# Gate products of a mixture-of-experts combine, moved from GpSimd to ScalarE inside a scan stage

## The chip, the cores and the metric

The kernel runs on one core of a Trainium2 chip. The metric is the device time of one execution, in microseconds (us), from the first to the last instruction and the launch around them; lower is better. The engines are PE (TensorE), DVE (VectorE), ACT (ScalarE), POOL (GpSimd) and SP (SyncE, which issues DMAs).

## The reference, cut to what matters

A two-layer network on an input of 16 sequences of 256 tokens with 128 features. Layer 0 adds to the input a bidirectional Mamba block with an FFT branch, and a mixture of 8 experts of which each token takes two. Layer 1 is a delta-rule attention and an FP4 feed-forward layer. The change touches the end of the mixture:

```
y = einsum('ecf,efh->ech', h1, W2) + b2          # experts' rows
out = zeros_like(x).at[tok].add(y * gate[..., None])
```

The kernel computes this per token: the two rows that its experts made are gathered, each is multiplied by its gate, and the two are added.

## The kernel before, in words

Stages run one after another: input norm, routing, experts, the scan stage (`mamba_fft`), the combine, layer 1. By the time the scan stage begins, the experts' rows lie in DRAM (`rows_scratch`) and the gates in SBUF (`gate`, two per token). The scan stage lasts from about 0.36 to 1.61 ms of the span and does two things side by side: the Mamba and FFT branch of layer 0, and, on GpSimd in its spare time, the weighing of the experts' rows.

It makes 8 **turns** (two sequences each) of 16 **units** (a direction r, a group of four states g, a half of the channels c). For unit `un`:

- ACT `decays` (L500): four exponentials in two pairs (e = 2un and 2un+1) into `dA` in PSUM. There are two buffers, so a pair waits for the scan two back.
- DVE `drive` (L714): `h` = `brow` x `dx`, 128x2048, both inputs in SBUF; then two `scan`s (L721) of `dA` and `h`; for even units `halve` (L727) adds halves of the product.
- POOL `weigh` (L402): two products of `h` with `crow`. That of unit un runs after `drive` of the next unit or the one after (odd `un`: after the `halve` of un-1).
- PE `total` (L651): sums `h` into `psY`, two units later.

Around this, in an order fixed by sorted due times on each engine: PE **jobs** for the next direction or sequence pair (DW the convolved input, DT, BC, DE, OUT, GZ), each evicted by ACT before PE may start the next, since they share the one bank `psG`; and the 14 **FFT stages** (`fft`, L617, L619), which share the bank `psF` in the same way. Each engine runs its list in order, so a wait holds all that stands behind it.

Two chains cross early in every turn but the first. (1) ACT evicts job DW1+1 (L463), takes square roots of the turn before (L526, needed by DVE L740), computes decays 6 and 7, evicts DT (L465); PE then does BC and the third FFT stage; ACT evicts that (L511) and takes a last square root (L530), for which DVE waits at L748. (2) ACT's DE evictions, L479 and L481 make `delta`, and decays 10 and 11 come right after them.

The experts' part has four steps per turn (n = 0 to 3, t = 4i + n). After `weigh` of unit 4n POOL copies two index columns (L408) and issues two indirect gathers into `chosen` (L412). After `weigh` of unit 4n + 2 it multiplies by the gates (L418), adds the two rows (L420) and issues a store (L422). At unit 6 the residual (L386) follows on POOL, and behind it SP stores x1 and loads `xtok` and the next `xnp`.

Of the kernel before, what the change touches and what calls it, by code (L numbers as in the profile page):

```python
# [7 lines left out]
ALU = mybir.AluOpType  # L8
ACT = mybir.ActivationFunctionType
# [5 lines left out]
P = 128  # L15
B, L, DM = 16, 256, 128
# [173 lines left out]
def mamba_fft(nc, x, xn_dram, xnT_dram, x1_dram, bc_dram, consts,  # L190
# [16 lines left out]
    with ExitStack() as ctx:  # L207
# [10 lines left out]
        chosen, index = sb("chosen", [P, 2, DM]), sb("index", [P, 2, 1], I32)  # L218
# [29 lines left out]
        index_ready, gathered, moe_step, moe_stored = sem("index_ready"), sem("gathered"), sem("moe_step"), sem("moe_stored")  # L248
# [13 lines left out]
        def fcb(o): return small_s[:, 92 + o:93 + o]  # L262
# [8 lines left out]
        def seq(i, j):  # L271

            return j - DW0 if isinstance(i, int) and i < 0 else i * JOBS + 6 + j
# [3 lines left out]
        n, limits = 0, np.cumsum(FFT_STEPS)  # L277
# [9 lines left out]
        with nc.Block() as block:  # L287
            def waiter(eng):
                def wait(semaphore, n):
                    if not (isinstance(n, int) and n <= 0):  # L290
                        eng.wait_ge(semaphore, n)
                return wait

            def turns(eng, turn):
                turn(0, False, True)
                with eng.Fori(1, NPAIR - 1) as i:
                    turn(i, True, True)
                turn(NPAIR - 1, True, False)
# [74 lines left out]
            @block.gpsimd  # L373
            def _(pool):
                wait = waiter(pool)
                pool.memset(G[:, :, :, 0:2], 0.0)
                pool.memset(G[:, :, :, 2 + L:], 0.0)
                pool.memset(xnp[:, :, 0:3], 0.0)
                pool.memset(xnp[:, :, 3 + L:], 0.0)
                pool.memset(one[:], 1.0).then_inc(pads_zeroed, 1)  # L380

                def residual(i, s):
                    pool.wait_ge(job_evicted, s + 1)
                    pool.wait_ge(xtok_loaded, i * 16 + 16)
                    xt = xtok[:].rearrange("p n d -> p (n d)")
                    pool.tensor_tensor(xt, xt, outs[:], ALU.add).then_inc(res_ready, 1)  # L386

                def weigh(i, un, has_next):

                    r, g, c = un // 8, un // 2 % 4, un % 2  # L390
                    if un - 1 in PRE:
                        pool.wait_ge(pre_done, i * len(PRE) + PRE.index(un - 1) + 1)
                    elif un == 0 and UNITS - 1 in PRE:
                        wait(pre_done, i * len(PRE))
                    elif un < UNITS - 1 or has_next:
                        pool.wait_ge(dbu_done, i * UNITS + un + 2)
                    for k in range(2):
                        pool.wait_ge(scan_done, i * 32 + 2 * un + k + 3)
                        if c == 0 and k == 0:
                            pool.wait_ge(crow_loaded[g % 2], 16 * (i * 4 + 2 * r + g // 2 + 1))  # L400
                        hs = h[:, un % NB, 2 * k:2 * k + 2, :]
                        pool.tensor_tensor(hs, hs, crow[:, g % 2, 2 * k:2 * k + 2, :], ALU.mult).then_inc(hc_done, 1)  # L402

                def experts_sum(i, n):

                    t = i * 4 + n
                    wait(moe_stored, t * 16)
                    pool.tensor_copy(index[:], row_of[:, :, bass.ds(t, 1)]).then_inc(index_ready, 1)  # L408
                    pool.wait_ge(index_ready, 2 * t + 1)
                    pool.sem_inc(index_ready, 1)  # L410
                    for k in range(2):
                        pool.indirect_dma_start(chosen[:, k, :], None, rows_dram,  # L412
                                                bass.IndirectOffsetOnAxis(ap=index[:, k, :], axis=0)).then_inc(gathered, 16)

                def experts_weigh(i, n):
                    t = i * 4 + n
                    pool.wait_ge(gathered, t * 32 + 32)
                    pool.tensor_tensor(chosen[:], chosen[:], gate[:, :, bass.ds(t, 1)].broadcast_to([P, 2, DM]), ALU.mult).then_inc(moe_step, 1)  # L418
                    pool.wait_ge(moe_step, 2 * t + 1)
                    pool.tensor_tensor(chosen[:, 0, :], chosen[:, 0, :], chosen[:, 1, :], ALU.add).then_inc(moe_step, 1)  # L420
                    pool.wait_ge(moe_step, 2 * t + 2)
                    pool.dma_start(moe_dram.rearrange("(t p) d -> t p d", p=P)[bass.ds(t, 1)].rearrange("t p d -> p (t d)"),  # L422
                                   chosen[:, 0, :]).then_inc(moe_stored, 16)

                def turn(i, has_last, has_next):
                    for un in range(UNITS):
                        weigh(i, un, has_next)
                        if un % 4 == 0:
                            experts_sum(i, un // 4)
                        if un % 4 == 2:  # L430
                            experts_weigh(i, un // 4)
                        if un == 6 and has_last:
                            residual(i - 1, seq(i, OUT))

                turns(pool, turn)
                residual(NPAIR - 1, seq(NPAIR - 1, DW0))
                pool.wait_ge(moe_stored, NPAIR * 4 * 16)

            @block.scalar
            def _(act):  # L440
# [48 lines left out]
                def decays(i, e):  # L489
# [10 lines left out]
                        ins = act.activation(dA[:, e % 2, n, :, 1:], dr, ACT.Exp, scale=negA[:, r, k:k + 1])  # L500
                    ins.then_inc(exp_ready, 1)

                def evict_fft(i, j):
                    act.wait_ge(fft_ready, i * FJOBS + j + 1)
                    if j < CV:
                        ins = act.activation(G[:, :, j, 2:2 + L], psF[:].rearrange("p (a k) -> p a k", a=2), ACT.Copy)
                    elif j < S3:
                        k = j - CV
                        if k == 0:
                            wait(z_taken, i)  # L510
                        ins = act.activation(Z[:, k, :, :], psF[:].rearrange("p (s k) -> p s k", s=2), ACT.Identity, bias=fcb(k))  # L511
                        if k == 3:
                            link(ins)
                            ins = act.activation(Z[:], Z[:], ACT.Silu)
                    elif j < S4:
                        k = j - S3
                        ins = act.activation(U[:, k % 2, k // 2, :], psF[:], ACT.Copy)
                    else:
                        ins = act.activation(Z[:, j - S4, :, :], psF[:].rearrange("p (a l) -> p a l", a=2), ACT.Square)
                    ins.then_inc(fft_evicted, 1)  # L520
# [11 lines left out]
                def turn(i, has_last, has_next):  # L532
                    steps_ = [(int(JOB_AT[j]) + 0.62 + JOB_AT[j] % 1 / 20, "job", j) for j in range(JOBS)]
                    steps_ += [(np.ceil(ends[j]) - 0.05 - (np.ceil(ends[j]) - ends[j]) / 5, "fft", j) for j in range(FJOBS)]
                    steps_ += [(e // 2 - 0.7 if e % 2 == 0 else e // 2 - 0.4, "decays", e) for e in range(2, 34)]
                    steps_ += [(at, "finish", k) for k, at in enumerate(END_ACT)]
                    for _, what, j in sorted(steps_):
                        if what == "fft":
                            evict_fft(i, j)
                        elif what == "decays" and j < 32:  # L540
                            decays(i, j)
                        elif what == "decays" and has_next:
                            decays(i + 1, j - 32)
                        elif what == "finish" and has_last:
                            finish(i - 1, j)
                        elif what == "job" and j == OUT:
                            if has_last:
                                evict(i - 1, seq(i, OUT), j)
                            else:
                                act.sem_inc(job_evicted, 1)  # L550
                        elif what == "job" and j < DW0:
                            evict(i, seq(i, j), j)
                        elif what == "job" and has_next:
                            evict(i + 1, seq(i, j), j)
                    act.sem_clear(act_step)
                    steps[0] = 0
# [1630 lines left out]
```

## Time and profile before

| | |
|---|---|
| runs | 2504.86, 2510.69, 2511.11 us; median 2510.69 |
| profiled execution | 2509.76 us, span 2508.0 us, clock 0.915 |
| PE busy | 1988.7 us (79%) |
| DVE busy | 1948.8 us (78%) |
| ACT busy | 1157.5 us (46%) |
| POOL busy | 1097.8 us (44%) |
| L402 POOL | x256, 596.4 us busy |
| L721 DVE | x256, 571.6 us busy |
| L714 DVE | x128, 359.9 us busy |
| L412 POOL | x64, 87.0 us busy |

Busy times are of the whole span. A row of the timeline gives start, length, engine, line, operation, tiles and count; a bracket at its end is the idle time before it and what ended that.

### The profile page before, as it was taken

Reading aid. Unit: us, or ns where it says so; the run is one execution under the profiler, and the core shown is the slowest. Engines: PE = TensorE matmul, PEld = TensorE weight load, DVE = VectorE, ACT = ScalarE, POOL = GpSimd, SP = SyncE. Lnnn points to the kernel's source line nnn. Section 1 sums busy time; section 2 is a strip of 40 time slices with the busy share of each in tenths; the row PEclk is TensorE's granted clock in tenths of the full one; section 3 lists DMA queues with packets and bytes.
Section 4 is the critical chain, followed back from the end, with each engine's and each line's share of the span. In section 5 each row is a group of like instructions: output and inputs, shape, how many; then the busy total and the mean of one; then the engine's idle time right before and its main releaser. Section 6 shows DMA issues by size and latency. Waiting matters only on the chain. (4 is left out here: it accounts for less than half of the span.)

```text
span 2508.0 us, 27126 instructions
## 1 busy us (share of the span) xinstructions
PE 1988.7 (79%) x8841; PEld 1210.8 (48%) x8841; DVE 1948.8 (78%) x1907; ACT 1157.5 (46%) x1991; POOL 1097.8 (44%) x764
## 2 busy tenths in 40 slices
PE   3702959989898898998989897403999999999996
PEld 3302823334343333443334333202887887887886
DVE  6710048999999999999999989387777877877866
ACT  2101445665656655566656554142443443443432
POOL 1064016767667676676776667202013113122120
PEclk7855979999999999999999999755999999999998
DMA  7102322433333333333433323251000000000000
GB/s 261 29 23 61 108 103 97 159 112 119 127 111 130 112 118 131 122 115 111 145 117 119 115 106 123 52 159 50 14 1 22 21 0 21 21 0 21 17 5 13
DMA packets 110375, 206.45 MB, mean 82 GB/s; under 512 B 10504, under 2 KB 87491, under 8 KB 93296
## 3 DMA queue, kind: packets, MB, share of 16 engines
q1 hardware_dynamic: 104432, 196.16, 22.0%
q0 software_dynamic: 5888, 9.61, 1.9%
q8 instruction: 29, 0.48, 0.1%
q14 instruction: 26, 0.21, 0.0%
HBM read 181.98 MB, written 27.26 MB: 83 GB/s over the span
## 5 line engine op out<-in xcount | busy, mean ns | idle before, releaser
L402 POOL TENSOR_TENSOR m_h<-m_h,m_crow 128x1024 f32<-128x1024 f32 x256 | 596.4, 2352 | 360.3 <-DVE m_h L714 274.0
L721 DVE TENSOR_TENSOR_SCAN m_h<-m_dA,m_h 128x1024 f32<-128x1024 f32 x256 | 571.6, 2274 | 45.1 <-ACT m_dA L500 39.4
L500 ACT ACTIVATE m_dA<-m_delta,m_negA 128x510 f32<-128x510 f32 x512 | 325.9, 677 | 138.6 <-DVE m_h L721 137.8
L651 PE MATMUL m_psY<-m_h,mc_ident 128*128 128x512 f32 x768 | 356.8, 601 | 26.7 <-DVE m_h L727 26.4
L714 DVE TENSOR_TENSOR m_h<-m_brow,m_dx 128x2048 f32<-128x2048 f32 x128 | 359.9, 2812 | 7.8 <-PE m_psY L651 7.1
L617 PE MATMUL m_psF<-m_G,mc_wf 128*128 128x512 f32 x640 | 301.0, 613 | 12.4 <-ACT m_Z L511 12.4
L651 PEld LDWEIGHTS m_psY<-m_h,mc_ident 128*128 128x128 f32 x768 | 145.1, 191 | 210.9 <-issue 171.1
L1545 PE MATMUL a_bank<-a_XT,a_M 128*128 128x128 f32 (+1 forms) x1536 | 198.3, 272 | 35.4 <-DVE a_XT L1888 34.6
L617 PEld LDWEIGHTS m_psF<-m_G,mc_wf 128*128 128x128 f32 x640 | 121.4, 195 | 185.5 <-issue 159.9
L1545 PEld LDWEIGHTS a_bank<-a_XT,a_M 128*128 128x128 f32 (+1 forms) x1536 | 172.5, 182 | 55.4 <-DVE a_XT L1888 50.8
L1545 PE MATMUL a_bank<-a_QT,a_X 128*128 128x128 f32 (+1 forms) x1536 | 174.3, 267 | 0.0
L1745 ACT ACTIVATE a_QT<-a_bank 128x256 f32<-128x256 f32 x192 | 74.2, 386 | 213.1 <-PE a_bank L1545 213.1
L1545 PEld LDWEIGHTS a_bank<-a_QT,a_X 128*128 128x128 f32 (+1 forms) x1536 | 165.4, 183 | 3.2 <-ACT a_QT L1745 3.2
L1509 POOL TENSOR_TENSOR a_bd<-a_fm,lc_masks 128x1024 f32<-128x1024 f32 x32 | 76.3, 2412 | 158.6 <-ACT a_fm L1745 158.6
L1888 DVE COPY_PREDICATED a_XT<-lc_levels,a_bank 128x256 f32<-128x256 int32 x192 | 97.0, 537 | 54.7 <-DVEq L1886 19.2
L601 PE MATMUL m_psG<-m_xnp,mc_wk 128*128 128x512 f32 x256 | 124.4, 631 | 18.3 <-DVE m_skip L801 9.0
L1515 POOL TENSOR_TENSOR a_xres<-a_xres,lc_lng 128x512 f32<-128x512 f32 x8 | 10.2, 1270 | 291.1 <-DVE a_xres L1952 291.1
L617 PE MATMUL m_psF<-mc_dft,m_ZF 128*128 128x512 f32 x256 | 120.2, 613 | 1.0
L959 POOL DMA_INDIRECT slots_scratch<-r_xbuf,r_ibuf x64 | 62.6, 979 | 119.8 <-issue 117.3
L601 PE MATMUL m_psG<-m_u,mc_xp 128*64 128x512 f32 (+1 forms) x128 | 70.2, 676 | 42.5 <-ACT m_dt L465 41.8
L412 POOL DMA_INDIRECT m_chosen<-rows_scratch,m_index x64 | 87.0, 1359 | 35.7 <-POOLq L410 26.0
L601 PEld LDWEIGHTS m_psG<-m_xnp,mc_wk 128*128 128x128 f32 x256 | 50.9, 202 | 88.8 <-issue 72.2
(326 smaller groups left out, 3399.7 us busy)
## 6 DMA issues: line engine op xcount, KB each, us to landing
m_brow<-bc_scratch SPq DMA_DIRECT2D x64, 1024.0 KB, 4.9
m_crow<-bc_scratch SPq DMA_DIRECT2D x64, 1024.0 KB, 4.6
cr_convw<-in_convw SPq DMA_DIRECT2D x1, 5120.0 KB, 22.6
e_w<-in_w SPq DMA_DIRECT2D x16, 256.0 KB, 2.8
slots_scratch<-r_zeros SPq DMA_DIRECT2D x1, 2560.0 KB, 8.7
e_xs<-slots_scratch SPq DMA_DIRECT2D x8, 320.0 KB, 4.9
rows_scratch<-e_ys POOLq DMA_DIRECT2D x8, 320.0 KB, 4.7
xrows<-in_x SPq DMA_DIRECT2D x4, 512.0 KB, 5.2
```

The lines of the kernel that those rows point to most:

```text
L402: pool.tensor_tensor(hs, hs, crow[:, g % 2, 2 * k:2 * k + 2, :], ALU.mult).then_inc(hc_done, 1)
L412: pool.indirect_dma_start(chosen[:, k, :], None, rows_dram, bass.IndirectOffsetOnAxis(ap=index[:, k, :], axis=0)).then_inc(gathered, 16)
L500: ins = act.activation(dA[:, e % 2, n, :, 1:], dr, ACT.Exp, scale=negA[:, r, k:k + 1])
L601: mm = pe.matmul(out, lhsT=lhsT, rhs=rhs, start=start, stop=stop)
L617: mm = pe.matmul(psF[:], lhsT=lhsT, rhs=rhs, start=n == 0, stop=n == len(mms) - 1)
L651: mm = pe.matmul(psY[:, c, :], lhsT=ident[:], rhs=turned(h[:, un % NB, n, :]), start=False, stop=un >= 14 and n == last - 1)
L714: dve.tensor_tensor(h[:, un % NB], brow[:, g % 2], dx[:, r, c, :].unsqueeze(1).broadcast_to([P, 4, ROW]), ALU.mult).then_inc(dbu_done, 1)
L721: dve.tensor_tensor_scan(hq, dA[:, k].rearrange("p n s l -> p (n s l)"), hq, 0.0, ALU.mult, ALU.add).then_inc(scan_done, 1)
L1509: ins = pool.tensor_tensor(bd[:, ck, s], rows, own, ALU.mult)
L1545: return pe.matmul(out, lhsT=lhsT, rhs=rhs, start=start, stop=stop, **kw)
L1745: return act.activation(out, in_, ACT.Copy)
L1888: return dve.copy_predicated(cols_h(T, 1 << k, t), mask.bitcast(I32), source)
```

## The change: two scaled copies on ACT

The 128x256 product by the gates (L418) leaves POOL. ACT gets `experts_scale` with two 128x128 copies, each with a scale per partition, behind a wait for both gathers of that step. It stands in ACT's order at 4n + 1.61: n = 0 right after decays 4 and 5 and before the eviction of DW1+1; n = 1 after decays 12 and 13, before the eviction of OUT; n = 2 after decays 20 and 21, before the eviction of DW0+1; n = 3 after decays 28 and 29, before the eviction of FFT stage 8. POOL keeps the index copy, the gathers, the add (which waits for ACT's second copy) and the store, where they were.

```diff
                 def experts_weigh(i, n):
                     t = i * 4 + n
-                    pool.wait_ge(gathered, t * 32 + 32)
-                    pool.tensor_tensor(chosen[:], chosen[:], gate[:, :, bass.ds(t, 1)].broadcast_to([P, 2, DM]), ALU.mult).then_inc(moe_step, 1)
                     pool.wait_ge(moe_step, 2 * t + 1)
                     pool.tensor_tensor(chosen[:, 0, :], chosen[:, 0, :], chosen[:, 1, :], ALU.add).then_inc(moe_step, 1)
...
+                def experts_scale(i, n):
+                    t = i * 4 + n
+                    act.wait_ge(gathered, t * 32 + 32)
+                    act.activation(chosen[:, 0, :], chosen[:, 0, :], ACT.Copy, scale=gate[:, 0, bass.ds(t, 1)])
+                    act.activation(chosen[:, 1, :], chosen[:, 1, :], ACT.Copy, scale=gate[:, 1, bass.ds(t, 1)]).then_inc(moe_step, 1)
...
+                    steps_ += [(4 * n + 2 - 0.39, "moe", n) for n in range(4)]
                     for _, what, j in sorted(steps_):
                         if what == "fft":
                             evict_fft(i, j)
+                        elif what == "moe":
+                            experts_scale(i, j)
```

## Rows read from the trace of the kernel before

**Rows 1.** Busy us of PE, PEld, DVE, ACT, POOL; clock, DMA share, GB/s: one turn.
```profile
677.00:830.00 153.00, 136.66 (x330) 58.42 (x329) 144.66 (x78) 92.21 (x125) 105.53 (x56) 0.98 0.34 123
```
**Rows 2.** Timeline of DVE, units 2 to 5 of the fourth turn.
```profile
837.05 1.19 DVE L740 TENSOR_REDUCE m_stat<-m_V 128x4 f32<-128x1024 f32 x1
...
851.12 0.18 DVE L748 RECIPROCAL m_stat<-m_stat 128x4 f32<-128x4 f32 x1 [1.92 <-ACT m_stat L530]
...
866.60 4.47 DVE L721 TENSOR_TENSOR_SCAN m_h<-m_dA,m_h 128x1024 f32<-128x1024 f32 x2 [2.46 <-ACT m_dA L500]
```
**Rows 3.** Timeline of ACT, same turn, around step 0's new place.
```profile
828.56 1.28 ACT L463 ACT_TABLE_LOAD   x1
830.99 0.69 ACT L463 ACTIVATE m_u<-m_psG,mc_small 128x512 f32<-128x512 f32 x1 [1.14 <-PE m_psG L601]
```
**Rows 4.** Timeline of PE, same turn: job BC.
```profile
839.09 2.82 PE L601 MATMUL m_psG<-m_u,mc_xp 128*32 128x512 f32 x4 [3.70 <-ACT m_dt L465]
```
**Rows 5.** Timeline of POOL, same turn: the second gather of step 0.
```profile
831.70 1.87 POOL L412 DMA_INDIRECT m_chosen<-rows_scratch,m_index  x1 [0.30 <-issue]
```
**Rows 6.** Instructions of the gathered rows' tile, 831 to 833 us: time to landing.
```profile
DMA to landing us min/median/max: 3.3/3.9/4.4
```
**Rows 7.** Groups of instructions by line and shape, the scan stage.
```profile
L500 ACT ACTIVATE m_dA<-m_delta,m_negA 128x510 f32<-128x510 f32 x504 | 320.8, 677 | 136.5 <-DVE m_h L721 135.7
...
L526 ACT ACTIVATE m_V<-m_V,m_stat 128x256 f32<-128x256 f32 x32 | 13.6, 496 | 5.7 <-DVE m_V L735 5.6
```
**Rows 8.** Timeline of ACT, third turn: the operations behind the new places of steps 1 and 3.
```profile
723.22 0.60 ACT L457 ACTIVATE m_outs<-m_psG 128x512 f32<-128x512 f32 x1 [4.11 <-PE m_psG L601]
...
791.90 0.60 ACT L517 ACTIVATE m_U<-m_psF 128x512 f32<-128x512 f32 x1
```
**Rows 9.** Timeline of POOL, third turn: second gather of step 3.
```profile
795.08 0.94 POOL L412 DMA_INDIRECT m_chosen<-rows_scratch,m_index  x1 [0.30 <-issue]
```
**Rows 10.** Instructions of the gathered rows' tile, 794.6 to 796 us: time to landing.
```profile
DMA to landing us min/median/max: 3.3/3.4/3.5
```
**Rows 11.** Timeline of PE, third turn: FFT stage 9; before it, job DW0.
```profile
748.48 3.71 PE L601 MATMUL m_psG<-m_xnp,mc_wk 128*128 128x512 f32 x8 [1.15 <-DMA m_xnp<-xnT_scratch]
...
795.74 3.60 PE L617 MATMUL m_psF<-mc_dft,m_ZF 128*128 128x512 f32 x8
```
**Rows 12.** Instructions of line L418 over the whole span.
```profile
L418 POOL TENSOR_TENSOR m_chosen<-m_chosen,gate x32: 609/2661/2673, 387.0 to 1579.4; 128x256 f32<-128x256 f32 x32
```
**Rows 13.** Timeline of POOL, third turn: step 1 to `weigh` of unit 7.
```profile
734.84 2.66 POOL L418 TENSOR_TENSOR m_chosen<-m_chosen,gate 128x256 f32<-128x256 f32 x1
737.58 1.32 POOL L420 TENSOR_TENSOR m_chosen<-m_chosen 128x128 f32<-128x128 f32 x1
...
740.18 1.29 POOL L386 TENSOR_TENSOR m_xtok<-m_xtok,m_outs 128x512 f32<-128x512 f32 x1
741.40 4.67 POOL L402 TENSOR_TENSOR m_h<-m_h,m_crow 128x1024 f32<-128x1024 f32 x2
```
**Rows 14.** Timeline of DVE, third turn: `drive` of units 8, 9 and 13, `halve` of 6.
```profile
734.51 2.52 DVE L714 TENSOR_TENSOR m_h<-m_brow,m_dx 128x2048 f32<-128x2048 f32 x1
736.95 1.63 DVE L727 TENSOR_TENSOR m_h<-m_h 128x1024 f32<-128x1024 f32 x1
...
742.88 5.35 DVE L714 TENSOR_TENSOR m_h<-m_brow,m_dx 128x2048 f32<-128x2048 f32 x1
...
781.55 4.12 DVE L714 TENSOR_TENSOR m_h<-m_brow,m_dx 128x2048 f32<-128x2048 f32 x1
```
**Rows 15.** Timeline of DVE, third turn: `drive` of unit 10, beside no product of POOL.
```profile
754.37 2.29 DVE L714 TENSOR_TENSOR m_h<-m_brow,m_dx 128x2048 f32<-128x2048 f32 x1
```
**Rows 16.** Busy time by engine, 684.3 to 688 us; PE's granted clock is third from last.
```profile
684.30:688.00 3.70, 3.64 (x5) 0.62 (x5) 3.60 (x5) 0.01 (x1) 0.00 (x0) 0.50 0.94 322
```
**Rows 17.** Timeline of ACT, first turn: eviction of DW1+1 begins.
```profile
375.23 1.28 ACT L463 ACT_TABLE_LOAD   x1
```
**Rows 18.** Timeline of POOL, first turn: second gather of step 0.
```profile
374.55 0.98 POOL L412 DMA_INDIRECT m_chosen<-rows_scratch,m_index  x1 [0.30 <-issue]
```

## The prediction

> **What bounds the kernel now.** I read the table by windows first, then the timelines of the engines over one turn, then the list of waits. In a steady turn of the scan stage DVE is busy 144.66 of 153 us, PE 136.66, POOL 105.53 and ACT 92.21 [rows 1]. So POOL looks spare and ACT the idlest, and the share alone would call the move free. The timelines say otherwise. DVE's few idle stretches end on ACT: 1.92 us at the reciprocal L748 and 2.46 us at the scan of unit 5 [rows 2]. Both hang on one serial chain: ACT evicts job DW1+1, does the square roots, decays 6 and 7, then DT; PE has waited 3.70 us for that last eviction when it starts BC [rows 4]; the third FFT stage and L511, L530 follow, then L748; and DE, `delta`, decays 10 follow in the same queues. Before the chain's first eviction ACT waits 1.14 us for PE [rows 3]. There is no slack in ACT here, though it is 60% busy: what delays ACT at 828.56 us delays DVE at 851.12 and 866.60 by as much.
>
> **What is added: a wait on ACT.** Copies on ACT stand in its list ahead of that chain, and wait for DMAs that POOL issues late.
>
> *Step 0.* ACT comes to it at 828.56 us [rows 3]. The second gather is issued at 831.70 [rows 5] and lands 4.4 us later, the longer of the two landings in that window [rows 6]: 836.10. The copies: 128x256 with a scale per partition takes 496 ns, 128x510 677 ns [rows 7], so 0.713 ns an element, and a 128x128 copy comes to 496 - 128 x 0.713 = 0.405 us. Bounds: not above 0.496, since it is smaller, nor below a free one; two in a row, with a little overlap, I take as 0.72 (0 to 1.0). They end at 836.82. The table load (1.28) and the eviction follow at 838.12 instead of 830.99: **+7.13 us** on the chain. Queued behind the wait on ACT are DW1+1's eviction, the square roots, decays 6 and 7 and DT; PE waits for the first and the last; DVE waits at L740 (837.05, then for the square roots) and, which decides, at L748, where its own slack of 1.92 us is on the wrong side: it was already waiting.
>
> *Step 1.* ACT would have waited 4.11 us for job OUT here anyway [rows 8]; its gather lands some 1.4 us ahead of the end of that wait. Nothing.
>
> *Step 2.* The gather has landed when ACT arrives, or within a fraction of a us; the copies' 0.72 us fall on evictions whose PE work has more slack than that before the next DVE wait. Nothing (at most 0.7).
>
> *Step 3.* ACT arrives at about 791.9 [rows 8]; the second gather is issued at 795.08 [rows 9] and lands 3.5 later [rows 10], 798.58; plus 0.72 and the eviction of FFT stage 8 (0.60) makes 799.9, and PE's stage 9, which stood at 795.74 [rows 11], goes 4.2 us later. This delays stages 9 to 13, `total` of 13 to 15 and decays 4 and 5 of the next turn. Those are then ready some 2.7 us later than before, which the wait of step 0 swallows, since that ends by POOL's gather and not by ACT's arrival. It costs nothing by itself in seven turns; in the last, where PE's sums end the stage, about 4.
>
> **What is removed: 32 products on POOL.** Their median is 2661 ns, their least 609 [rows 12]: the rest is waiting. At step 1 L418 starts at 734.84 while DVE's L714 runs to 737.03, and ends 0.47 after it; L420 then lasts until 0.32 after DVE's L727 [rows 13, 14]. So POOL's product and DVE's product with two SBUF inputs run one after the other. Without L418 the add takes its place and ends near 737.45 instead of 738.90, and the store, the residual and `weigh` of unit 7, which stands right behind the residual [rows 13], come 1.45 us earlier. That matters to DVE: `drive` of unit 9 lasts 5.35 us because it waits for `weigh` of unit 7 to end at 746.07 (746.07 + 2.28 = 748.35); beside no POOL product a `drive` takes 2.29 [rows 14, 15]. It ends 1.45 us earlier. By unit 10 only 1.15 of this is left, because the next scan waits for ACT, ACT for PE, and PE for the load of `xnp`, which follows the residual: PE's wait for it is 1.15 [rows 11] and cannot shrink by more. Steps 2 and 3 have the same form (`drive` of unit 13: 4.12 us [rows 14]) and give 1.45 each, with ACT's exponentials just in time. Step 0's product hides in a POOL wait of over 6 us: nothing. Together **-4.05 us** a turn. Bounds: nothing, if DVE's earlier start is eaten at the next exponentials, and 6.5, the whole of the three stretched `drive`s ((5.35 - 2.29) + 2 x (4.12 - 2.29) = 6.7), of which the add keeps some.
>
> The Trainium skill, "SBUF — State Buffer" (section "SBUF: two separate sides"), says that the port pair which DVE and GpSimd share is an exclusive lock, taken for a whole instruction, so that the loser fully blocks. The trace agrees in the size of the blocks (2.66 us where 0.61 would do), but not in the unit: the 5.35 us `drive` waited for both instructions of the `weigh` pair, not for one. By either reading the gain is the 1.45 above, since the first half of `weigh` would not be over when `drive` arrives; what the rule alone would forecast is the second rival.
>
> **Side effects, bounded.** After a PE idle of 3.70 us the clock granted was 0.50, the lower of the two levels, and the four matmuls of BC took 3.6 us [rows 16] instead of 2.82 [rows 4]. PE will idle longer, twice a turn: 0 to +0.9 us a turn on the chain; I take +0.5. On the other side, the second gather of step 0 takes 1.87 us to issue beside DVE's L735, and one without such company 0.94 [rows 5, 9]. PE's delay from step 3 makes DVE wait about 1.3 us before L735, so part of the 0.93 may come back: 0 to -0.93; I take -0.5. The two cancel.
>
> **The sum.** The six middle turns: 6 x (7.13 - 4.05) = +18.5. First turn: the gather is issued at 374.55 [rows 18] as shortly as that of rows 9, so it lands at about 378.05; + 0.72 = 378.77 against 375.23 [rows 17]: +3.5, less gains of 4.05: -0.5. Last turn: +7.1, gains of steps 1 and 2 (-2.6), +4.2 at the end: +8.7. In all +26.7 on the profiled execution's 2509.76 us: **2536 us**. That execution is 0.9 below the median of the runs (2510.69), which is nothing against the terms.
>
> **Rivals.** (1) *No gain.* The wait costs what I say, but DVE's earlier starts are lost at the next exponentials: 6 x 7.13 + 3.5 + 7.1 + 4.2 = +57.6, **2567 us**. For: ACT's exponentials behind step 2 and 3 are ready only just in time. Against: before, the scans between unit 6 and unit 1 of the next turn wait for ACT at unit 10 alone. (2) *Faster.* The wait is absorbed and only the lock's relief is left: 7 x -4.05 = -28, **2481 us**; this is what the lock rule of "SBUF — State Buffer" says when taken alone, and ACT's low share speaks for it. It decides if the gather of step 0 lands before ACT has done decays 5, that is if it is issued 7.5 us sooner, or if L748 had 7 us of slack. Against: both rows show the contrary. (3) *Cancelled.* The relief reaches its bound of 6.5 and the gather comes 0.93 sooner: 6 x (7.13 - 0.93 - 6.5) = -2, first turn -3, last turn about +6: +1, **2511 us**. (4) *It doesn't do what it says:* the add on POOL would wait for ACT and save nothing. At step 1 ACT is done by 723 and POOL asks at 734.84, so no.
>
> **How the numbers follow.** Forecast 0.65, no gain 0.13, cancelled 0.10, faster 0.12. What can be told from no change is about 0.3%, 7.5 us. The forecast's own range, with copies, clock and gains at nearer bounds, is 2519 to 2555. The range reaches down to the cancelled case, 2508, and up towards the first rival, 2562; outside are faster and part of rival 1. Slower by over 0.3%: 0.78; within: 0.10; faster: 0.12.
>
> **What would show it.** Per turn: ACT idle of some 5 to 7.5 us before a copy at steps 0 and 3, ended by the gather's DMA, and hardly any at 1 and 2; DVE's wait at L748 and PE's before DT and BC longer; L418 gone and L420 at step 1 under 2.7 us with `weigh` of unit 7 about 1.45 earlier after unit 6; `drive` of units 9 and 13 shorter by about 1.5 us; turns some 3 us longer. Wrong if ACT's wait is under 3 us at step 0, if table loads appear around the copies, or if the turns don't lengthen.

## The result, and the profile after

The changed kernel takes 2534.76 us (median of 4, 2532.81 to 2536.56) against 2509.56 us of the kernel before in the same runs: ratio 1.0103, 95% interval 1.0086 to 1.0121, so slower by 1%. The forecast was 2536. The profiled execution has a span of 2531.1 us, 23.1 more.

The starts of the reciprocal on DVE, one a turn, show where. Before they lie at 541.7, 697.4, 851.1, 1008.1, 1162.0, 1316.3, 1472.0 and 1601.1 us; after at 548.9, 706.0, 863.1, 1020.2, 1177.1, 1331.6, 1490.8 and 1622.0. So the loss is 7.3 us up to the first, 11.5 over the six turns between the first and the seventh (155.05 us a turn before, 156.98 after), 2.1 to the last, and 2.2 behind it. "A turn" below is this mean over six.

The page's list of busy time, and then, by line, the 32 pairs of copies on ACT with their minimum, median and maximum ns:

```profile
PE 2004.2 (79%) x8841; PEld 1220.7 (48%) x8841; DVE 1924.6 (76%) x1907; ACT 1173.8 (46%) x2055; POOL 1048.6 (41%) x732
```
```profile
L504 ACT ACTIVATE m_chosen<-m_chosen,gate x32: 384/401/403, 377.7 to 1586.4; 128x128 f32<-128x128 f32 x32
...
L505 ACT ACTIVATE m_chosen<-m_chosen,gate x32: 384/386/390, 378.0 to 1586.7; 128x128 f32<-128x128 f32 x32
```

DVE works 24 us less and POOL 49 less, ACT only 16 more, and yet the span is longer: the time went into waits. ACT's table loads in the scan stage are 146 before and after, so the copies brought none. The list of waits over the scan stage (total us, times, longest):

```profile
ACT m_chosen L504 <- DMA m_chosen<-rows_scratch,m_index: 68.8, 21, 7.0
...
DVE m_y L740 <- PE m_psY L658: 39.1, 8, 15.4
...
PE m_psF L624 <- ACT m_U L521: 28.7, 8, 4.3
...
DVE m_stat L755 <- ACT m_stat L534: 25.3, 8, 4.9
```

The first three are new, or nearly so: before, DVE waited at the product with `psY` once, at the stage's end, and PE never for the eviction of stage 8 as long as this. The timeline of ACT over steps 1, 2, 3 of one turn and step 0 of the next shows which step waits (line numbers are 7 higher than before beyond the new function):

```profile
730.53 0.40 ACT L504 ACTIVATE m_chosen<-m_chosen,gate 128x128 f32<-128x128 f32 x1 [2.81 <-DMA m_chosen<-rows_scratch,m_index]
...
767.86 0.39 ACT L504 ACTIVATE m_chosen<-m_chosen,gate 128x128 f32<-128x128 f32 x1
...
804.61 0.40 ACT L504 ACTIVATE m_chosen<-m_chosen,gate 128x128 f32<-128x128 f32 x1 [5.63 <-DMA m_chosen<-rows_scratch,m_index]
...
839.53 0.39 ACT L504 ACTIVATE m_chosen<-m_chosen,gate 128x128 f32<-128x128 f32 x1
...
842.04 0.69 ACT L461 ACTIVATE m_u<-m_psG,mc_small 128x512 f32<-128x512 f32 x1 [0.52 <-PE m_psG L608]
```

Step 3 waits 4.3 to 7.0 us in all eight turns, step 1 up to 3.2, harmlessly ahead of OUT, step 2 hardly ever. Step 0, from which the prediction drew the loss, waits 2.87 us in the first turn and 0 to 1.3 in the others: ACT comes to it late already. Behind its copies ACT even waits 0.52 us for PE. PE and DVE over the same stretch:

```profile
805.84 6.24 PE L624 MATMUL m_psF<-mc_dft,m_ZF 128*128 128x512 f32 x8 [4.28 <-ACT m_U L521]
```
```profile
838.70 1.23 DVE L740 TENSOR_TENSOR m_y<-m_psY,m_sz 128x1024 f32<-128x1024 f32 x1 [3.75 <-PE m_psY L658]
...
863.05 0.18 DVE L755 RECIPROCAL m_stat<-m_stat 128x4 f32<-128x4 f32 x1 [4.85 <-ACT m_stat L534]
```

PE idles 4.28 us for stage 8's eviction and then needs 6.24 us for stage 9, which took 3.60 [rows 11]; over the eight turns it idles 2.5 to 4.3 us there, and stage 9 takes 5.4 to 6.6. The windows of the idle stretch and of stage 9 show why; the granted clock stands third from last:

```profile
801.60:805.80 4.20, 0.00 (x0) 0.00 (x0) 4.20 (x3) 1.19 (x4) 4.18 (x3) 0.80 0.16 21
805.80:812.20 6.40, 6.24 (x8) 2.38 (x8) 6.24 (x4) 2.47 (x5) 1.62 (x2) 0.59 0.50 183
```

The clock was 0.59 over stage 9, mostly its lower level of 1.2 GHz. So PE is some 7 us late in this turn, `total` 15 is, and DVE waits for it at L740. Coming late costs DVE once more, at its next product, L742 (L735 before). It took 1.21 us in every turn; now it runs while POOL is in `weigh` of unit 1, ends 1.1 us after that pair, and lasts 1.89 to 3.75 us in the seven turns. This product before the change, then the product and the pair in the change:

```profile
831.54 1.21 DVE L735 TENSOR_TENSOR m_V<-m_Z 128x1024 f32<-128x1024 f32 x1
```
```profile
839.84 1.91 DVE L742 TENSOR_TENSOR m_V<-m_Z 128x1024 f32<-128x1024 f32 x1
...
835.99 4.67 POOL L402 TENSOR_TENSOR m_h<-m_h,m_crow 128x1024 f32<-128x1024 f32 x2
```

The relief is there as well. On POOL the add stands in the product's place, and DVE's `drive` of units 9 and 13 last 3.94 and 2.73 us instead of 5.35 and 4.12 [rows 14]:

```profile
743.44 2.50 POOL L418 TENSOR_TENSOR m_chosen<-m_chosen 128x128 f32<-128x128 f32 x1
...
748.46 4.66 POOL L402 TENSOR_TENSOR m_h<-m_h,m_crow 128x1024 f32<-128x1024 f32 x2
```
```profile
751.33 3.94 DVE L721 TENSOR_TENSOR m_h<-m_brow,m_dx 128x2048 f32<-128x2048 f32 x1
...
788.58 2.73 DVE L721 TENSOR_TENSOR m_h<-m_brow,m_dx 128x2048 f32<-128x2048 f32 x1
```

### The profile page after: what moved, and what is told of

The parts are those of the page before. It is cut to its first block and busy times, and to the rows that moved or that the text cites. A ratio compares the mean times of both kernels' runs of the same rounds, so it can differ in the third digit from the quotient of the medians.

```text
span 2531.1 us, 27182 instructions
## 1 busy us (share of the span) xinstructions
PE 2004.2 (79%) x8841; PEld 1220.7 (48%) x8841; DVE 1924.6 (76%) x1907; ACT 1173.8 (46%) x2055; POOL 1048.6 (41%) x732
## 5 line engine op out<-in xcount | busy, mean ns | idle before, releaser
L721 DVE TENSOR_TENSOR m_h<-m_brow,m_dx 128x2048 f32<-128x2048 f32 x128 | 327.5, 2559 | 8.4 <-PE m_psY L658 7.9
L624 PE MATMUL m_psF<-mc_dft,m_ZF 128*128 128x512 f32 x256 | 135.4, 679 | 28.7 <-ACT m_U L521 28.7
L624 PEld LDWEIGHTS m_psF<-mc_dft,m_ZF 128*128 128x128 f32 x256 | 53.6, 217 | 108.3 <-issue 72.2
```

The costliest lines, as they stand in the source:

```text
L624: mm = pe.matmul(psF[:], lhsT=lhsT, rhs=rhs, start=n == 0, stop=n == len(mms) - 1)
L721: dve.tensor_tensor(h[:, un % NB], brow[:, g % 2], dx[:, r, c, :].unsqueeze(1).broadcast_to([P, 4, ROW]), ALU.mult).then_inc(dbu_done, 1)
```

## The experiments

Two theories were held against each other. A, the prediction's: step 0's wait carries the loss and swallows step 3's. B, from the trace after: step 3's wait comes first and swallows step 0's. All runs were compared with the kernel before on the same chip.

| kernel | median us | ratio to before, 95% | a turn, us |
|---|---|---|---|
| before, three sets of runs | 2509.56, 2510.69, 2508.85 | 1 | 155.05 |
| the change | 2534.76 | 1.0103 (1.0086 to 1.0121) | 156.98 |
| relief: no product | 2487.41 | 0.9907 (0.9890 to 0.9923) | 151.41 |
| step 0 on POOL | 2532.06 | 1.0087 (1.0070 to 1.0104) | 156.99 |
| step 3 on POOL | 2550.86 | 1.0157 (1.0140 to 1.0174) | 160.20 |
| moved | 2488.01 | 0.9913 (0.9897 to 0.9930) | 151.73 |
| step 3 late | 2538.58 | 1.0121 (1.0104 to 1.0138) | 158.14 |
| PE filled | 2528.71 | 1.0085 (1.0068 to 1.0101) | 156.87 |
| waits only | 2564.51 | 1.0222 (1.0205 to 1.0239) | 161.25 |

**Relief alone.** From the kernel before:

```diff
                     pool.wait_ge(gathered, t * 32 + 32)
-                    pool.tensor_tensor(chosen[:], chosen[:], gate[:, :, bass.ds(t, 1)].broadcast_to([P, 2, DM]), ALU.mult).then_inc(moe_step, 1)
+                    pool.sem_inc(moe_step, 1)
```

> The product by the gates is left out altogether: POOL adds the two gathered rows as they are, ACT is as before the change. This prices the relief of the port alone. The prediction's term: -4.05 us in seven turns, -28, about 2481. A theory in which DVE's earlier starts are lost at the next exponentials: -8 at most, 2502 or more. If the whole of the stretched drives came back (6.5 a turn): 2464.

2487.41, 23.3 us faster: 3.64 a turn. The relief is real and nearly as large as its term of 4.05.

**Step 0 back on POOL.** From the change:

```diff
+                    if n in (0,):
+                        pool.wait_ge(gathered, t * 32 + 32)
+                        pool.tensor_tensor(chosen[:], chosen[:], gate[:, :, bass.ds(t, 1)].broadcast_to([P, 2, DM]), ALU.mult).then_inc(moe_step, 1)
...
-                    steps_ += [(4 * n + 2 - 0.39, "moe", n) for n in range(4)]
+                    steps_ += [(4 * n + 2 - 0.39, "moe", n) for n in (1, 2, 3)]
```

> Steps 1 to 3 on ACT as in the change, step 0's product back on POOL (where it cost nothing). Theory A, the prediction's: step 0's wait carries the whole loss and step 3's is swallowed by it, so with step 0 gone only the last turn pays for step 3: 2510 - 28 + 4, about 2485. Theory B, read from the trace after: step 3's wait comes first, PE falls idle behind it and runs FFT stage 9 at the lower clock, and ACT comes so late to step 0 that this waits 0 to 1.3 us only; then step 0's removal gives only its copies and that rest, 6 to 14 us: 2520 to 2529.

2532.06, with the same turn as the change to within 0.02 us. A is refuted: without step 0 the loss per turn is all there, from step 3 alone. B's range was missed too, on the high side: the intervals of the two kernels overlap, so step 0 costs nothing that can be told here.

**Step 3 back on POOL** (`n in (3,)` on POOL, steps 0 to 2 on ACT).

> Steps 0 to 2 on ACT as in the change, step 3's product back on POOL. Theory A: step 0 costs 7.1 us in each of seven turns, against gains of 2.6 from steps 1 and 2: 2510 + 6 x 4.5 + 1 + 4.5, about 2543, slower than the change. Theory B: ACT arrives at step 0 earlier by what step 3 had cost, and waits 4 to 6 us there for the gather; the gather itself comes 1.45 later without step 3's relief; the two nearly cancel in the middle turns and the last turn gains 5: 2524 to 2538. Neither separates sharply in the time; the wait in ACT's row at step 0 (7 by A, 4 to 6 by B) and DVE's at the product with psY (none, against 3.75 in the change) do.

2550.86, slower than either theory's range. Without step 3 ACT waits 7.71 us at step 0, and DVE waits where the prediction had put it, at the reduction behind the square roots and at the reciprocal. ACT, DVE and the second gather on POOL in one turn:

```profile
849.33 0.40 ACT L507 ACTIVATE m_chosen<-m_chosen,gate 128x128 f32<-128x128 f32 x1 [7.71 <-DMA m_chosen<-rows_scratch,m_index]
```
```profile
855.07 1.22 DVE L750 TENSOR_REDUCE m_stat<-m_V 128x4 f32<-128x1024 f32 x1 [4.87 <-ACT m_V L533]
...
871.89 0.18 DVE L758 RECIPROCAL m_stat<-m_stat 128x4 f32<-128x4 f32 x1 [4.63 <-ACT m_stat L537]
```
```profile
840.21 2.25 POOL L408 COPY m_index<-row_of 128x2 int32 x1
...
844.76 1.88 POOL L412 DMA_INDIRECT m_chosen<-rows_scratch,m_index  x1 [0.30 <-issue]
```

Two things differ from the change here: step 3's wait is gone, and its relief has gone back to POOL with the product. *Step 3 late*, below, keeps the relief, and its turn is 2.05 us shorter.

So step 0 costs a lot when it stands alone, and nothing behind step 3. In time the costs are not a sum: the later of two waits on one queue hides behind the earlier one.

**Moved.** Step 0 behind the eviction of DT, step 2 behind that of DT0, step 3 behind FFT stage 9; three steps are later, one stays.

```diff
-                    steps_ += [(4 * n + 2 - 0.39, "moe", n) for n in range(4)]
+                    steps_ += [(at, "moe", n) for n, at in enumerate((2.637, 5.61, 10.637, 14.85))]
```

> The change with two steps later in ACT's order: step 0 behind the eviction of DT, step 2 behind that of DT0, step 3 behind FFT stage 9; step 1 where it was. By the trace ACT idles there and the gathers have landed. If the loss is the waits' place (A and B alike): no wait on ACT of more than 1 us that a following operation feels, and the time is that of the relief alone, 2478 to 2490. If the copies themselves or ACT's fuller list cost: 2500 or more.

2488.01: the relief alone, to within the interval, though ACT makes every copy. It beats the kernel before by 0.9% and the change by 1.8% (2488.01 against 2534.76, in different runs). Steps 0 to 3 of one turn on ACT wait for nothing but at step 1, ahead of OUT:

```profile
677.45 0.39 ACT L504 ACTIVATE m_chosen<-m_chosen,gate 128x128 f32<-128x128 f32 x1
714.18 0.40 ACT L504 ACTIVATE m_chosen<-m_chosen,gate 128x128 f32<-128x128 f32 x1 [2.80 <-DMA m_chosen<-rows_scratch,m_index]
758.31 0.39 ACT L504 ACTIVATE m_chosen<-m_chosen,gate 128x128 f32<-128x128 f32 x1
789.77 0.39 ACT L504 ACTIVATE m_chosen<-m_chosen,gate 128x128 f32<-128x128 f32 x1
```

So the copies cost nothing; their places were the whole loss.

**Step 3 late**, the others as in the change:

```diff
+                    steps_ += [(at, "moe", n) for n, at in enumerate((1.61, 5.61, 9.61, 14.85))]
```

> The change with step 3 alone later in ACT's order, behind FFT stage 9, so that its wait is gone and POOL's relief stays whole; step 0 waits where the change put it. If the two waits' costs add up, taking one away gains: well under 2535. If the change pays the larger of two costs in turn (theory B: step 3's delay hides step 0's wait), step 0's wait comes back in full, some 6 to 8 us on ACT in each of seven turns: turns of about 158 to 159 us, 2535 to 2545, no faster than the change though a wait is gone. The prediction's sum for this case is 2510 + 6 x 3.1 + 6.6 - 2.6 = 2532.

2538.58. A wait of about 5 us a turn is gone and the kernel is no faster; step 0 waits again:

```profile
688.21 0.40 ACT L504 ACTIVATE m_chosen<-m_chosen,gate 128x128 f32<-128x128 f32 x1 [6.33 <-DMA m_chosen<-rows_scratch,m_index]
```

That is B. Its turn, 158.14 us, is 3.09 over the one before: the size that the prediction had worked out for the change, 7.13 - 4.05 = 3.08. The whole, 2538.58, is 6.6 above the 2532 of that sum. On the profiled execution 3.9 of this come before the first reciprocal and 2.8 behind the last.

**PE filled.** From the kernel with step 0 on POOL: four matmuls into the idle bank `psG` ahead of PE's wait for stage 8's eviction; nobody reads their result.

```diff
+                                if j == S3 + 3:
+                                    pe.wait_ge(job_evicted, seq(i, 14 if has_next else 8) + 1)
+                                    for _ in range(4):
+                                        pe.matmul(psG[:], lhsT=ident[:], rhs=dft_s[:, 0, 0, :], start=True, stop=True)
```

> As the kernel with step 0 back on POOL (2532), and PE does four more 128x512 matmuls, read by nobody, into the idle bank psG where it waits for FFT stage 8's eviction behind step 3 (idle 4.1 to 4.3 us, after which stage 9 takes 6.2 us instead of 3.6). If the clock that falls in that idle stretch is a part of step 3's cost, stage 9 takes 3.6 us again and up to 2.6 us a turn come back: 2513 to 2522. If the wait alone is the cost and the slow stage 9 is hidden behind something else: 2530 to 2534. If the four matmuls themselves delay PE: above 2534.

2528.71, between the ranges that were written down; the ratio, 1.0085, is that of the kernel without the filler (1.0087). Stage 9 is fast again, and nothing comes of it. PE, ACT, DVE, POOL and a window (PE's clock third from last) of one turn:

```profile
802.02 3.70 PE L631 MATMUL m_psF<-mc_dft,m_ZF 128*128 128x512 f32 x8 [0.61 <-ACT m_U L524]
...
845.19 3.62 PE L611 MATMUL m_psG<-m_u,mc_xp 128*32 128x512 f32 x4 [5.11 <-ACT m_dt L466]
```
```profile
838.95 1.70 ACT L533 ACTIVATE m_V<-m_V,m_stat 128x256 f32<-128x256 f32 x4 [1.28 <-DVE m_V L749]
```
```profile
833.48 5.43 DVE L749 TENSOR_TENSOR m_V<-m_Z 128x1024 f32<-128x1024 f32 x1
...
833.16 4.65 POOL L402 TENSOR_TENSOR m_h<-m_h,m_crow 128x1024 f32<-128x1024 f32 x2
```
```profile
845.10:848.70 3.60, 3.51 (x4) 0.53 (x4) 3.50 (x5) 0.04 (x1) 0.00 (x0) 0.50 0.00 0
```

The same product, POOL's `weigh` and BC in the kernel without the filler, same turn:

```profile
838.46 3.05 DVE L745 TENSOR_TENSOR m_V<-m_Z 128x1024 f32<-128x1024 f32 x1
...
835.74 4.67 POOL L402 TENSOR_TENSOR m_h<-m_h,m_crow 128x1024 f32<-128x1024 f32 x2
...
848.76 1.90 PE L611 MATMUL m_psG<-m_u,mc_xp 128*32 128x512 f32 x4 [3.71 <-ACT m_dt L466]
```

DVE waits 1.36 us for `total` 15 instead of 3.76, but what it gains there it loses in the product behind it, which lasts 5.43 us instead of 3.05: in both kernels the product ends 1.1 us after POOL's `weigh` of unit 1. ACT's square roots then wait 1.28 us for it, where they did not wait, and PE idles 5.11 us ahead of BC instead of 3.71. BC at the lower clock explains nothing here: without the filler BC took 3.62 us, too, in six of the seven turns that have it behind the square roots. So the clock's fall at stage 9 is real and not, by itself, what the turn's length hangs on. That POOL's `weigh` holds DVE instead is read from the traces; no run tested it by itself.

**Waits only.** The product stays on POOL; ACT waits at the change's places and copies something else.

```diff
-                    act.activation(chosen[:, 0, :], chosen[:, 0, :], ACT.Copy, scale=gate[:, 0, bass.ds(t, 1)])
-                    act.activation(chosen[:, 1, :], chosen[:, 1, :], ACT.Copy, scale=gate[:, 1, bass.ds(t, 1)]).then_inc(moe_step, 1)
+                    act.activation(spare[:, 0, :], ident[:], ACT.Copy, scale=gate[:, 0, bass.ds(t, 1)])
+                    act.activation(spare[:, 1, :], ident[:], ACT.Copy, scale=gate[:, 1, bass.ds(t, 1)])
```

> The product stays on POOL as before the change; ACT waits for the gathers at the change's four places and makes two copies of the identity matrix, scaled by the gates, into a spare tile that nobody reads. This prices the waits without the relief. If cost and relief are independent terms: the change's 2535 + 23 = 2558. The prediction's first rival (no gain): 2567. If the waits cost less without the relief: under 2550.

2564.51, some 55 us of waits: 6.5 more than independent terms would give (2558), and close to the first rival's 2567. The change's 25 net are this less a relief of about 30, more than the 23 of the relief alone.

## Why the prediction was right, and where it was not

- *What bounds the stage*: right. ACT's place in the chain, not its share, decided; the reciprocal's wait grew from 14.8 us over eight turns to 25.3.
- *The copies*: 0.384 to 0.403 us each, worked out as 0.405; free in every place where ACT idles.
- *The relief*: forecast -4.05 a turn, measured -3.64 alone. The lock was read rightly: the three stretched `drive`s shrank by about 1.4 us each. (The 748.35 in that reading is the start of the scan behind the `drive`, which itself ends at 748.23, 742.88 + 5.35 [rows 14].) By the Trainium skill, "SBUF — State Buffer" (section "SBUF: two separate sides"), the loser of the shared port fully blocks; L749 lasting 5.43 us beside POOL's `weigh` instead of 1.21 agrees with that, and again it outlasts one POOL product (2.35).
- *Steps 1 and 2*: right as far as the runs tell. Step 1 stands in the same place in the moved kernel, which loses nothing by it, and step 2 hardly waits; neither was taken out by itself.
- *Step 0 against step 3*: the step of the prediction that failed, though the total came out near. "It costs nothing by itself in seven turns" was said of step 3, whose delay step 0's wait was to swallow. It went the other way round: step 3 alone gives the whole of the change's turn (156.99 against 156.98), and step 0's wait fell to 0 to 1.3 us. PE's delay behind step 3 was sized at 4.2 us; in the turn shown it was 4.28 us of idling and 2.64 more for stage 9 at the lower clock. For DVE some 1.3 us of waiting were expected from it; 3.0 to 3.8 came at L740, and 0.7 to 2.5 more in the product behind that, beside POOL's `weigh`. So ACT arrives at step 0 about when the gather lands, or after it.
- *The sum*: 26.7 us on the profiled execution, measured 23.1. By stretches: up to the first reciprocal +6.6 were expected (first turn -0.5, then step 0 of the second), 7.3 came; six turns +18.5, 11.5 came; the end +1.6, 2.1 came, and 2.2 behind it that nothing here explains. The nearness of the total is in part luck. The two steps' waits happen to cost nearly the same (turns of 156.99 us with step 3's and 158.14 with step 0's, against 151.41 with the relief alone), and of the 7.0 us that the six turns fell short, 3.4 came elsewhere. The 2.2 behind the stage are there in the kernel without the product, too (909.1 us from the last reciprocal to the end, 906.9 before), so the copies are not their cause.
- *The small difference between them.* With both waits the turn is 1.16 us shorter than with step 0's alone (156.98 against 158.14). One difference stands in all seven turns that have both waits: the second gather of step 0 takes 0.94 or 0.95 us to issue and lands 3.5 to 3.9 us after its start, where it takes 1.87 or 1.88 and lands after 4.4 to 4.7 with step 3 late. In the change DVE is still waiting for PE then and runs no product beside it. The prediction had bounded this relief at 0.93 and taken half. That it makes the 1.16 was not tested by itself.

POOL's second gather of step 0 in one turn, in the change and with step 3 late:

```profile
835.02 0.94 POOL L412 DMA_INDIRECT m_chosen<-rows_scratch,m_index  x1 [0.30 <-DVE m_h L734]
```
```profile
841.66 1.87 POOL L412 DMA_INDIRECT m_chosen<-rows_scratch,m_index  x1 [0.30 <-issue]
```

- *Rivals*: "no gain" had its price right (2567, measured 2564.51 where the relief is taken out), but its cause, a relief lost at the exponentials, did not come; and "faster" its size (2481; 2488 once the wait was really out of the way). Its condition was the one named: that the gather lands before ACT asks for it.

## What to carry to other kernels

Work moved to an idle engine brings its wait along, and an in-order queue makes that wait everybody's behind it: look for a place in the queue where the engine idles anyway and the data has landed. Here three numbers in a list of due times turned a loss of 25 us into a gain of 23. Where two such waits stand in one loop, price each with the other taken out; they don't add, and taking one away can show nothing.

## What the runs showed of the hardware that was not expected

POOL's add of 128x128, alone 0.45 us, lasted 2.50 us in the place of the product (which had lasted 2.66): nearly all of either is waiting for DVE, so a smaller operation on POOL saves little of its own time there, and the saving came from having one operation fewer. And keeping PE busy through one idle stretch raised the clock behind it, from 0.61 to 1.00 over stage 9, while it stood at 0.50 over BC, behind the next stretch. Equal idling did not give equal clocks: before the change, behind 3.70 us of it, BC took 1.90 us in one turn and 3.62 in another.
